# Narrow attention in steps of a tile and half the heads

### Which function is being tuned?

```python
def narrow(x, ctx, g):                 # x, ctx: 64 sequences x 64 tokens x 256
    q, k, v = heads(f(x) @ Wq + bq), heads(f(ctx) @ Wk + bk), heads(f(ctx) @ Wv + bv)
    scores = einsum('bhqd,bhkd->bhqk', q, k) * 16 ** -0.5
    scores = where(mask, scores, finfo.min)
    return x + out(einsum('bhqk,bhkd->bhqd', softmax(scores), v))
```

### Which lines change?

Scores are made for a tile at a time, in every second slot. Each matmul contracts over 64 rows: rows 0 to 63 write one score bank and rows 64 to 127 the other, in turns, with 128 moving columns instead of 256. A step of the later work is no longer a sequence with all heads but a tile's two sequences with half the heads. The keys have two masked copies instead of four, the queries two copies masked by a scale of ScalarE over all 128 partitions, so that the zeroing of q_block goes. The values' matmuls are as many as before and write the two halves of the output columns in turns. The mask is laid out for both attentions in the new order by GpSimd (two operations on 1024 columns instead of one on 512).

```diff
-QH = 4
+QH = 2
...
-            def narrow_score(g, b):
-                n, s = UNITS * g + b, b // 4
-                if b % 4 == 0:
+            def narrow_score(g, t):
+
+                n, s = UNITS * g + 2 * t, t // 2
+                if t % 2 == 0:
                     pe.wait_ge(*((first_queries_read[s], 1) if g == 0 else (front_read[s], front_use(s, "q1") + 1)))
                     if g == 0 or s == 0:
                         pe.wait_ge(front_read[s], front_use(s, f"k{g}") + 1)
-                if n > UNITS:
+                if n >= UNITS:
                     pe.wait_ge(last_keys_read, KT)
-                wait_count(pe, biased, n - 1)
+                wait_count(pe, biased, n)
                 for m in range(KT):
-                    mm = pe.matmul(score_banks[n % 2][:, m * HALF:(m + 1) * HALF],
-                                   q_block[:, m, b, :, :].rearrange("p h n -> p (h n)"),
-                                   k_block[:, m, b, :, :].rearrange("p h n -> p (h n)"), start=True, stop=True)
-                mm.then_inc(scored, 1)
+                    for u in range(2):
+                        for half, rows in enumerate(HALVES):
+                            first = (m * 2 + u) * P
+                            mm = pe.matmul(score_banks[half][:, first:first + P], q_block[rows, m, 2 * t + u, :, :].rearrange("p h n -> p (h n)"),
+                                           k_block[rows, m, 2 * t + u, :, :].rearrange("p h n -> p (h n)"),
+                                           start=True, stop=True)
+                            if m == KT - 1 and u == 1:
+                                mm.then_inc(scored, 1)
...
-                    for half in range(2):
-                        for j in range(2):
-                            pair = m * QH + half * 2 + j
-                            mm = pe.matmul(head_banks[tile % 2][HALVES[b % 2], pair * PAIR_COLUMNS:(pair + 1) * PAIR_COLUMNS],
-                                           probsT[:, b % 2, m * 2 + j, half * SEQ:(half + 1) * SEQ], v_block[:, b, pair, :],
+                    for j in range(2):
+                        pair = m * PAIRS // KT + b % 2 * 2 + j
+                        for u in range(2):
+                            mm = pe.matmul(head_banks[tile % 2][HALVES[u], pair * PAIR_COLUMNS:(pair + 1) * PAIR_COLUMNS],
+                                           probsT[:, b % 2, m * 2 + u, j * SEQ:(j + 1) * SEQ], v_block[:, b // 2 * 2 + u, pair, :],
                                            start=True, stop=True)
...
-                        if 0 <= slot - start < UNITS:
-                            narrow_score(g, slot - start)
+                        if slot - start in range(0, UNITS, 2):
+                            narrow_score(g, (slot - start) // 2)
...
-                act.wait_ge(zeroed, 2)
                 wait_count(act, scored, 4 * (s + 1) * g)
+                if g:
+                    act.wait_ge(bk_ready, 1)
                 units, bank = slice(4 * s, 4 * s + 4), front[s] if g else head_banks[s]
                 for m in range(KT):
-                    for half, part in enumerate(HALVES):
-                        last = nc.scalar.activation(q_block[part, m, units, half, :],
-                                                    bank[part, m * HALF:(m + 1) * HALF].rearrange("p (b n) -> p b n", n=SEQ),
-                                                    ACT.Identity, bias=col("bq1", m)[part] if g else 0.0)
+                    for j in range(2):
+                        last = nc.scalar.activation(q_block[:, m, units, j, :],
+                                                    bank[:, m * HALF:(m + 1) * HALF].rearrange("p (b n) -> p b n", n=SEQ),
+                                                    ACT.Identity, scale=col("in_quarter", j),
+                                                    bias=bq_block[:, m, j:j + 1] if g else 0.0)
...
-                    elif 4 <= slot < 7:
-                        narrow_read_key(1, 0, range(3 * (slot - 4), min(3 * (slot - 3), KT * QH)))
+                    elif 4 <= slot < 6:
+                        narrow_read_key(1, 0, range(QH * (slot - 4), QH * (slot - 3)))
...
-                if n == 0:
-                    dve.wait_ge(mask_ready, 1)
+                if b == 0:
+                    dve.wait_ge(mask_ready, g + 1)
                 wait_count(dve, turned, n - NARROW_DEPTH + 1)
-                bias = mask_bias[:, g, b * SEQ:(b + 1) * SEQ].rearrange("p (a n) -> p a n", a=1)
+                bias = mask_bias[:, g, b // 2, :].rearrange("p (a n) -> p a n", a=1)
                 here = probs[:, b % NARROW_DEPTH, :, :]
-                nc.vector.scalar_tensor_tensor(out=here, in0=score_banks[n % 2][:, :].rearrange("p (h n) -> p h n", n=SEQ),
-                                               scalar=NARROW_SCALE, in1=bias.broadcast_to([P, HEADS // 2, SEQ]),
+                nc.vector.scalar_tensor_tensor(out=here.rearrange("p (m h) n -> p m (h n)", m=KT),
+                                               in0=score_banks[n % 2][:, :].rearrange("p (m n) -> p m n", m=KT),
+                                               scalar=NARROW_SCALE, in1=bias.broadcast_to([P, KT, 2 * QH * SEQ]),
...
+                last = nc.vector.tensor_scalar(bq_block[:, m, :], columns[:, COLUMNS["in_quarter"][0]:COLUMNS["in_quarter"][0] + 2],
+                                               col("bq1", m), None, ALU.mult)
...
-            nc.gpsimd.memset(q_block[:].rearrange("p k b h n -> p (k b h n)"), 0.0).then_inc(zeroed, 1)
...
-            nc.gpsimd.tensor_tensor(mask_bias[:, 0, :].rearrange("p (b n) -> p b n", n=SEQ),
-                                    mask_bias[:, 1, :].rearrange("p (b n) -> p b n", n=SEQ),
-                                    mask_factor[:, :].rearrange("p (b a) -> p b a", a=1).broadcast_to([P, UNITS, SEQ]),
-                                    ALU.mult).then_inc(mask_ready, 1)
+            every_unit = mask_once[:, :].rearrange("p (b a n) -> p b a n", a=1, n=SEQ).broadcast_to([P, UNITS, QH, SEQ])
+            factors = mask_factor[:, :].rearrange("p (b a c) -> p b a c", a=1, c=1).broadcast_to([P, UNITS, QH, SEQ])
+            places = mask_bias[:].rearrange("p g t (u j n) -> p g (t u) j n", u=2, j=QH)
+            nc.gpsimd.tensor_tensor(places[:, 0], every_unit, factors, ALU.mult).then_inc(mask_ready, 1)
...
+            nc.gpsimd.tensor_copy(places[:, 1], every_unit).then_inc(mask_ready, 1)
...
+            "in_quarter": (np.arange(P)[:, None] // (QH * NHD) % 2 == np.arange(2)[None, :]).astype(np.float32),
```

More of the change, by code:

```diff
@@ L180, in column_layout @@
 def column_layout():
-    sizes = [("in_block", QH), ("gate", 1)]
+    sizes = [("in_block", QH), ("in_quarter", 2), ("gate", 1)]
     sizes += [(f"{s}_{name}", KT) for name in ("ctx0", "x1", "x2", "x3", "x4", "x5") for s in ("gamma", "beta")]
@@ L219, in cross_attention_stack @@
         columns, rows = sbuf("columns", [P, COLUMN_COUNT]), sbuf("rows", [P, len(ROWS), D])
-        bk_block = sbuf("bk_block", [P, KT, QH])
+        bk_block, bq_block = sbuf("bk_block", [P, KT, QH]), sbuf("bq_block", [P, KT, 2])
         stats, count_seen = sbuf("stats", [P, TILES, 6]), sbuf("count_seen", [P, 1])
@@ L224, in cross_attention_stack @@
         minus_one, mask_scale = sbuf("minus_one", [P, 1]), sbuf("mask_scale", [P, 1])
-        mask_bytes, mask_bias = sbuf("mask_bytes", [P, TOK], U8), sbuf("mask_bias", [P, 2, TOK])
+        mask_bytes, mask_once = sbuf("mask_bytes", [P, TOK], U8), sbuf("mask_once", [P, TOK])
         best_bias, mask_factor = sbuf("best_bias", [P, UNITS]), sbuf("mask_factor", [P, UNITS])
@@ L230, in cross_attention_stack @@
         out_bias, spare = sbuf("out_bias", [P, 1]), sbuf("spare", [P, 1])
-        row_max, row_sum = sbuf("row_max", [P, NARROW_DEPTH, QH * 2]), sbuf("row_sum", [P, NARROW_DEPTH, QH * 2])
-        inv_sum, inv_heads = sbuf("inv_sum", [P, NARROW_DEPTH, QH * 2]), sbuf("inv_heads", [P, 2, HEADS])
+        row_max, row_sum = sbuf("row_max", [P, NARROW_DEPTH, HEADS // 2]), sbuf("row_sum", [P, NARROW_DEPTH, HEADS // 2])
+        inv_sum, inv_heads = sbuf("inv_sum", [P, NARROW_DEPTH, HEADS // 2]), sbuf("inv_heads", [P, 2, HEADS])
         K_FLOATS, V_FLOATS = 2 * UNITS * KEYS, TILES * 2 * WHD
@@ L244, in cross_attention_stack @@
             probs, probsT = local("probs", NARROW_DEPTH, HEADS // 2, SEQ), local("probsT", 2, 4, P)
+            mask_bias = local("mask_bias", 2, TILES, 2 * QH * SEQ)
             c0T_hi, c0T_lo = (local(f"c0T_{part}", KT, TOK, dtype=F32R) for part in ("hi", "lo"))
@@ L1053, in narrow_read_value @@
                 act.wait_ge(front_full[s], front_use(s, f"v{g}") + 1)
-                act.wait_ge(zeroed, 2)
+                act.wait_ge(zeroed, 1)
                 if g:
@@ L1372, in place_swapped_values @@
                 dve.wait_ge(v_swapped[s], 32 * (g + 1))
-                dve.wait_ge(zeroed, 2)
+                dve.wait_ge(zeroed, 1)
                 if g:
@@ L1620, in _ @@
             dve.wait_ge(mask_scaled, 1)
```

(6 more changed lines are left out.)

### What did one profiled run look like?

How to read it: one execution, slowest core, us unless ns; L and a number is a source line. 1 busy time by engine, 2 the same in 40 slices (tenths; PEclk the granted TensorE clock), 3 DMA queues, 4 the chain that set the end, 5 groups by cost and what they waited for, 6 DMA issues and landing times.

```text
span 429.0 us, 8257 instructions; the slowest of 8 cores (424.9 to 429.0 us)
## 1 busy us (share of the span) xinstructions
PE 404.4 (94%) x3170; PEld 351.8 (82%) x3170; DVE 252.3 (59%) x501; ACT 245.2 (57%) x458; POOL 130.0 (30%) x136
## 2 busy tenths in 40 slices
PE   6888999998999999899999999999899999999897
PEld 5776888787898766678988878898778888878897
DVE  6668678584757546656444553547364536566743
ACT  2767734835676455537554555355556454667662
POOL 3445232732140302326251451343035410111300
PEclk9689999999999999999999999999999999999999
DMA  6947050230124200503032053125110103011001
GB/s 173 281 125 197 2 147 1 42 108 2 50 63 141 93 2 0 196 2 112 15 122 75 2 174 121 56 97 156 64 51 0 50 2 95 34 70 51 0 2 50
DMA packets 9990, 32.41 MB, mean 76 GB/s; under 512 B 1312, under 2 KB 3168, under 8 KB 9952
## 3 DMA queue, kind: packets, MB, share of 16 engines
q1 hardware_dynamic: 9952, 31.88, 23.7%
HBM read 30.31 MB, written 0.52 MB: 72 GB/s over the span
## 4 chain that ended last, share of the span: by engine, by line
PE 61%; issue 17%; DVE 9%; POOL 5%; DMA 4%; ACT 2%; SPq 1%; POOLq 0%; DVEq 0%; ACTq 0%
PE bank L479 29%; PE bank L724 5%; PE bank L884 5%; PE bank L866 4%; PE bank L625 3%; PE bank L595 3%; DMA early_store<-in_ctxT 3%; PE bank L844 2%; POOL probs_wide L1758 2%; DVE x_norm L1329 2%; PE bank L779 2%; DMA chain_raw<-in_chain 1%; PE bank L463 1%; PE bank L856 1%; PE bank L605 1%
## 5 line engine op out<-in xcount | busy, mean ns | idle before, releaser
L1758 POOL TENSOR_TENSOR probs_wide<-exp_wide,inv_sum 128x256 f32<-128x256 f32 x32 | 21.5, 672 | 122.6 <-DVE inv_sum L1573 122.6
L1286 DVE TENSOR_TENSOR chain_lo<-chain_raw,chain_hi 128x1024 fp32r<-128x1024 f32 x28 | 44.2, 1588 | 12.3 <-ACT chain_hi L982 12.3
L1186 ACT ACTIVATE q_wide<-bank,columns 128x512 f32<-128x512 f32 x32 | 22.0, 686 | 37.6 <-PE bank L479 37.4
L479 PE MATMUL bank<-xT_hi,chain_hi 128*128 128x256 f32 (+1 forms) x148 | 39.0, 346 | 3.2 <-DVE chain_lo L1286 2.3
L479 PE MATMUL bank<-xT_lo,chain_hi 128*128 128x256 f32 (+1 forms) x148 | 37.2, 334 | 0.3 <-DVE xT_lo L1343 0.2
L479 PE MATMUL bank<-xT_hi,chain_lo 128*128 128x256 f32 (+1 forms) x148 | 36.8, 330 | 0.0
L982 ACT ACTIVATE chain_hi<-chain_raw 128x1024 fp32r<-128x1024 f32 x28 | 29.2, 1051 | 12.2 <-DMA chain_raw<-in_chain 8.5
L1561 DVE TENSOR_REDUCE row_max<-bank 128x4 f32<-128x260 f32 x32 | 13.6, 424 | 37.9 <-PE bank L844 37.9
L1715 POOL TENSOR_TENSOR kv_lo<-kv_raw,kv_hi 128x1024 fp32r<-128x1024 f32 x11 | 26.3, 2391 | 22.4 <-ACT kv_hi L988 22.2
L1694 POOL TENSOR_TENSOR rstd<-rstd,minus_half 128x2 f32<-128x2 f32 x14 | 10.2, 729 | 72.2 <-DVE rstd L1322 72.2
L479 PE MATMUL bank<-kv_hi,cT_hi 128*128 128x256 f32 x128 | 28.4, 304 | 3.0 <-DVE late_store L1300 0.9
(11 more groups left out here) (199 smaller groups left out, 1120.7 us busy)
## 6 DMA issues: line engine op xcount, KB each, us to landing
chain_raw<-in_chain SPq DMA_DIRECT2D x28, 512.0 KB, 3.9
kv_raw<-in_kv SPq DMA_DIRECT2D x11, 768.0 KB, 4.5
contexts<-in_kv SPq DMA_DIRECT2D x5, 768.0 KB, 5.0
v_there<-v_here SPq DMA_DIRECT2D x8, 128.0 KB, 3.6
rows<-in_rows SPq DMA_DIRECT2D x1, 640.0 KB, 10.1
contexts<-in_ctx SPq DMA_DIRECT2D x2, 256.0 KB, 3.4
x_norm<-in_xT SPq DMA_DIRECT2D x1, 512.0 KB, 8.1
early_store<-in_ctxT SPq DMA_DIRECT2D x1, 512.0 KB, 13.8
```

The source lines that it names most:

```text
L479: mm = pe.matmul(to, stationary(left, k), moving(right, k), start=(n == 0 and k == 0), stop=(n == len(parts) - 1 and k == depth - 1))
L1186: nc.scalar.activation(q_wide[:, h % 2, :], front[0][:, :], ACT.Identity, bias=col(f"bq_w{i}", h)).then_inc(front_read[0], 1)
L1286: nc.vector.tensor_tensor(chain_lo[:, at, :], chain_raw[:, b % CHAIN_RAW, :], chain_hi[:, at, :].bitcast(F32), ALU.subtract).then_inc(chai ...
L1758: nc.gpsimd.tensor_tensor(probs_wide[:, h % 2, :, :], exp_wide[:, h % 2, :, 0:SEQ], inv, ALU.mult).then_inc(w_normed, 1)
```

### How long did it take before?

| what | value |
|---|---|
| time, median of 3 runs | 431.14 us (430.95 to 431.42) |
| the profiled execution's span, slowest of 8 cores | 429.0 us (others from 424.9) |
| PE, PEld, DVE, ACT, POOL busy in the span | 404.4, 351.8, 252.3, 245.2, 130.0 us |
| chain that ended last | PE 61%, issue 17%, DVE 9%, POOL 5% |
| PE busy in 20 to 30, 30 to 40, 40 to 50, 80 to 90, 90 to 100 us | 8.36, 7.90, 10.00, 10.00, 9.65 us |
| granted TensorE clock in 10 to 20, 20 to 30, 30 to 110 us | 0.66, 0.83, 1.00 |
| PE's waits in 0 to 110 us for chain_lo of DVE (L1286) | 4.7 us in 3 waits |

### What was predicted before the run?

TensorE was taken as the limit from 40 to 100 us: 12 us off it, a third lost leaving 8, plus about 1 us at the start less half a microsecond, net 8.5 us, giving 422.6 us, range 417.5 to 428.0.

### Did it help?

Change in run time: +0.83%.

| kernel | median | runs | ratio of the runs to those of the kernel before on the same chip |
|---|---|---|---|
| before | 431.04 us | 430.95 to 431.42 | |
| after | 434.76 us | 434.20 to 435.69 | 1.0083 (1.0057 to 1.0108) |

The account below looks back on a forecast made before the run.

Parts of the forecast that it names:

- TensorE would be relieved by 12 us: Narrow attentions: cheaper values take 6.4 us and cheaper scores 5.6 us off TensorE, together 12 us.
- Values were put at 0.65 us a unit: Narrow attentions: changing column halves lets neighbouring matmuls overlap, 1.05 to 0.65 us a unit, 6.4 us off TensorE.
- scores at 1.3 us a tile: Narrow attentions: row halves overlap like column halves, 2.02 to 1.3 us a tile, 5.6 us off TensorE.
- only a third of it would be lost, leaving 8 us: Narrow attentions: slots shrink close to what VectorE and the bias-to-exponential chain need; a third goes, 8 us stay.
- the start would gain about half a microsecond net: Start: half the key copies saves about 1 us; wider query copies and longer GpSimd mask work take back about half.
- The way in which it could become slower: Scores: row halves do not overlap and shape switches stall; scores lose some 5 us, 433 us; chance of slower 0.08.

### Why was the prediction wrong?

The kernel became 0.8% slower (431.04 to 434.76 us, ratio 1.0083, 1.0057 to 1.0108) where 422.6 us was forecast. The main cause of the outcome is TensorE's granted clock: the change takes work from TensorE in stages in which other engines set the pace; TensorE then stands still more often, and behind the pauses its clock is 1.2 instead of 2.4 GHz, which makes the work that is left slower. From the first narrow scores to the last values the mean core spends 13.2 us at the low clock after the change and 2.8 us before it. The second cause is a start that is 3.6 us later on the mean core. With only the small operations that delay the start moved back, the changed kernel took 1.0036 of the time before (1.0004 to 1.0067); with TensorE's waits in the two narrow attentions filled as well, in part or in full, by matmuls that compute nothing, it took 0.9917 (0.989 to 0.9944). So the clock was worth about 5.1 us and the start about 2.0 us, the latter less certain, since its interval overlaps that of the changed kernel. The fillings are no gain in themselves: those of the first attention, put into the kernel before, made it 0.42% slower.

- **That TensorE would be relieved by 12 us was right, and low.** Values were put at 0.65 us a unit and took 0.59 (1.05 before); scores at 1.3 us a tile and took 1.10 (2.02 before). That is 16 x 0.46 + 8 x 0.92 = 14.7 us. With the scores of one row half at a time, eight instructions took 1.09 us, as long as sixteen on both halves in turns: two row halves do run together. The Trainium skill, TensorE: Matmul & The Clock Gate, "Part 3: Packing small matmuls — row/col tiling", says that matmuls in distinct row groups run concurrently; the trace agrees.
- **The step that failed: that only a third of it would be lost, leaving 8 us.** It took TensorE to be the limit from 40 to 100 us since it was idle only for short waits. But a full engine in an in-order program with fixed slots need not be the limiting one. In the second attention, from the queries of its second half to its last values, TensorE was relieved of 6.5 us (eight units' values, 8 x 0.46, and five units' scores at 1.01 us before against two tiles' at 1.10 us after). But 24.8 us is what remains of the stretch's 26.9 us whether the scores cost 1.10 us a tile or 2.2 us, as long as the clock stays up: 2.1 us was all that could be had. Up to TensorE's last group of scores the pace is set by ScalarE, which takes the high part of the weights only after the queries, and by VectorE behind it: with 2.4 us of idle work put in, this group started 9.67 us behind the stretch's start, just as without. And what could be had the low clock took back (2.2 us): the stretch stayed at 27.1 us. TensorE's work is not free everywhere, for the 2.2 us scores made the stretch ahead of it 12.2 us long instead of 11.0. Between the first attention's projection and these queries nothing was gained either (11.1 us before, 11.0 us after, on every core), and in the first attention only 0.9 us of the some 7 us that TensorE was relieved of there. The rest became waits: TensorE's waits grew from 4.1 to 7.3 us in the first attention and from 1.1 to 4.7 us in the second.
- **Missing from the sum: both score banks at once.** A tile's scores fill both banks, so TensorE must wait for the bias of every earlier unit; before, it could be one unit ahead. On all eight cores TensorE stands still for 2.24 to 2.26 us in one piece at the second attention's fourth tile. With the scores given back to one bank a slot this wait was gone. The pause itself cost nothing at the end of the stretch, which took 24.8 us on the one core where the clock held; it cost through the clock.
- **Missing from the sum: the clock.** On the slowest core TensorE was busy for 1.74 of 4 us from 88 to 92 us, and the granted clock in the next 4 us was 0.53, against 1.00 on the same core before. Ten idle matmuls (2.4 us), put a tile ahead, filled a wait of 1.0 us there and left 0.89 us of the 2.26; the clock stayed at 1.00 on all eight cores and the stretch went from 27.1 to 24.8 us. The Trainium skill, the same page, "HAM oscillation — how this bites in real kernels", tells of a kernel in which waits of TensorE throttle its clock again and again; this case agrees, with waits for other engines in place of the DMA waits there.
- **That the start would gain about half a microsecond net was wrong in sign.** It came 3.6 us later (20.1 to 23.7 us, mean of the cores). Halving the key copies did take 1.3 us off VectorE, but the change put two more small operations on VectorE ahead of the part that TensorE waits for, and longer mask operations on GpSimd beside them; a small one then takes up to 2.4 us instead of 0.22. With the four operations moved behind that part the first scores came at 19.4 us. Whether their number or the longer mask operations did more was not tried apart. The delay hits cores unevenly: 5.1 to 7.2 us on four, 2.5 us on one, from -0.9 to 1.1 us on three; the three cores that ended last (432.0 to 432.5 us) are all among the four.
- **The way in which it could become slower was named wrongly.** 433 us was given for row halves that do not overlap. They overlap; the time came near for other reasons, by luck.
- **Open.** Of the first attention it is not settled what the least is that it needs: with no time at the low clock it took 45.5 us with the fillings, and 42.9 to 43.3 us on the four best cores with one bank a slot (at most 0.9 us of low clock). The two were not tried together. Nor is it known why the same pause lowers the clock on some cores and not on others: the 2.25 us wait passed without it on one core of eight.

### What carries over to other kernels?

Ask of a busy engine what its stage takes with less work on it: find the chain through the other engines between the stage's marks, and put only the distance down to that chain into the sum. On TensorE, price each new pause twice, once as idle time and once as the work behind it at the lower clock; a batch that is twice as coarse and takes both buffers makes pauses where none were. And before small VectorE operations are added ahead of a critical one, look at what GpSimd runs beside them.

### What did the runs show of the hardware?

- Matmuls of 64 rows by 128 columns on alternating row halves, with separate banks, cost half of what they cost on one half: 16 instructions in 1.10 us against 8 in 1.09 us. Values on alternating column halves: 16 in 0.59 us against 1.05 us on one half.
- The low clock can outlast the pause by far although TensorE is then busy all the time: with the scores of one row half in each slot, one core was at 0.50 from 40 to 50 us with TensorE busy for 10.00 of 10 us, where another with the same program was at 1.00.
- What the low clock cost a fixed piece of program: 24.80 us with none of it, 26.2 to 26.3 us with 3.2 to 3.7 us, 27.8 us with 6.7 us, on the cores of one execution.
- A VectorE operation on 128x2 elements took 0.22 us, and 1.96 and 2.38 us beside GpSimd operations of 1.90 and 2.33 us; the ends agree within 0.03 us.
